# Routed expert tiles: hidden rows computed token-major from the weights in place, instead of feature-major from a copied weight block

**Trace summary.** How to read it: one execution, slowest core, us unless ns; L and a number is a source line. 1 busy time by engine, 2 the same in 40 slices (tenths; PEclk the granted TensorE clock), 3 DMA queues, 4 the chain that set the end, 5 groups by cost and what they waited for, 6 DMA issues and landing times. The chain is left out here.

```text
span 887.3 us, 20542 instructions
## 1 busy us (share of the span) xinstructions
PE 824.1 (93%) x7936; PEld 352.7 (40%) x7936; DVE 725.8 (82%) x929; ACT 682.4 (77%) x1338; POOL 184.1 (21%) x360
## 2 busy tenths in 40 slices
PE   4398899999999999999999999999999999799997
PEld 2133122222223322222332222233223399799997
DVE  5698899999999999999999999998983045554445
ACT  2385799999998999999789999978999822444442
POOL 5064200000003100000410000131007514310175
PEclk9599899999999999999999999999999999999999
DMA  4743831202132020213201020300001120122235
GB/s 136 132 118 85 247 69 37 59 5 59 29 91 57 8 59 5 59 34 81 42 5 42 5 41 23 81 6 5 6 6 31 52 60 1 34 76 61 69 104 146
DMA packets 60241, 50.25 MB, mean 57 GB/s; under 512 B 11793, under 2 KB 49777, under 8 KB 60145
## 3 DMA queue, kind: packets, MB, share of 16 engines
q1 hardware_dynamic: 58096, 44.74, 21.1%
q0 software_dynamic: 2048, 4.20, 1.7%
HBM read 29.38 MB, written 19.14 MB: 55 GB/s over the span
## 5 line engine op out<-in xcount | busy, mean ns | idle before, releaser
L1214 DVE TENSOR_REDUCE neg_max<-ps 128x1 f32<-128x1024 f32 x512 | 586.7, 1212 | 23.2 <-PE ps L916 22.5
L767 ACT ACTIVATE probs<-ps 128x512 f32<-128x512 f32 x1024 | 554.1, 597 | 35.4 <-PE ps L930 22.4
L974 PE MATMUL ps<-probs,v_aug 128*32 128x256 f32 x4096 | 327.7, 392 | 12.3 <-ACT o_rows L811 5.9
L916 PE MATMUL ps<-k_aug,q_aug 48*128 48x512 bf16 x1024 | 308.4, 386 | 21.8 <-DMA k_aug<-k_parts 15.0
L930 PE MATMUL ps<-q_aug,k_aug 51*128 51x512 bf16 x1024 | 308.1, 384 | 1.4 <-DVE max_parts L1236 1.0
L974 PEld LDWEIGHTS ps<-probs,v_aug 128*32 128x32 f32 x4096 | 81.1, 108 | 221.6 <-issue 118.8
L930 PEld LDWEIGHTS ps<-q_aug,k_aug 51*128 51x128 bf16 x1024 | 61.3, 94 | 207.1 <-ACT probs L767 175.2
L1393 DVE TENSOR_TENSOR probs<-probs,ps 128x384 f32<-128x384 f32 x78 | 43.1, 553 | 102.0 <-ACT probs L825 40.2
L825 ACT ACTIVATE probs<-ps 128x384 f32<-128x384 f32 x78 | 38.2, 491 | 59.1 <-PE ps L1086 39.6
L916 PEld LDWEIGHTS ps<-k_aug,q_aug 48*128 48x128 bf16 x1024 | 57.6, 94 | 45.3 <-DVE neg_max L1214 28.3
L1099 PE MATMUL ps<-probs,q_aug 128*128 128x128 f32 x552 | 69.4, 275 | 2.9 <-DVE q_aug L1406 2.8
(11 more groups left out here) (120 smaller groups left out, 405.6 us busy)
## 6 DMA issues: line engine op xcount, KB each, us to landing
q_parts<-probs SPq DMA_DIRECT2D x24, 128.0 KB, 2.3
k_parts<-probs SPq DMA_DIRECT2D x24, 128.0 KB, 2.3
q_aug<-q_parts SPq DMA_DIRECT2D x32, 96.0 KB
k_aug<-k_parts SPq DMA_DIRECT2D x32, 96.0 KB
probs<-x_sorted SPq DMA_DIRECT2D x46, 64.0 KB
y_sorted<-probs SPq DMA_DIRECT2D x46, 64.0 KB
w<-L_ffn_w_eDF SPq DMA_DIRECT2D x2, 1408.0 KB, 8.3
x_sorted<-zeros SPq DMA_DIRECT2D x7, 384.0 KB, 2.8
```

The costliest lines, as they stand in the source:

```text
L767: act.activation(probs[:, n % 2, head_at(n, p), :], ps[:, ring_bank("scores", n, p), :], ACT.Exp).then_inc(exp_done, 1)
L916: mm = pe.matmul(ps[:, tr_bank(w) + half, :], q_aug[rows, g % NG, pair, t * P:(t + 1) * P], k_aug[rows, g % NG, pair, half * CH:(half + 1) ...
L974: mm = pe.matmul(ps[32 * j:32 * j + 32, ACC, queries], v_aug[:, g % 2, t, j, :], probs[:, n % 2, j, queries], start=(t == 0 and part == 0) ...
L1214: dve.tensor_reduce(neg_max[:, w // UNITS % 2, u:u + 1], ps[:, tr_bank(w):tr_bank(w) + 2, :], mybir.AxisListType.XY, ALU.max, negate=True) ...
```

**Timings so far.**

| what | value |
|---|---|
| profiled execution / its span | 889.13 us / 887.3 us |
| TensorE busy, matmuls (weight loads) | 824.1 us, 93% (352.7 us, 40%) |
| VectorE / ScalarE / GpSimd busy | 82% / 77% / 21% |
| 780 to 860 us alone: TensorE matmuls / VectorE / ScalarE busy | 79.72 / 39.99 / 35.40 us of 80 |
| granted clock of TensorE in that stretch | 1.00 of full speed |
| last output matmuls (L1109), start and length | 879.95 us, 2.42 us |
| last gather (L685) issued on GpSimd; last add on VectorE (L1416) | 880.83 us; 883.56 us, 0.69 us |

**Computes.**

```python
# a = 4096 tokens, D = 128, F = 352, E = 8, top-1
routed_in_EaD = gates_Ea[:, :, None] * x_aD[None, :, :]
mid_EaF = silu(einsum('ead,edf->eaf', routed_in_EaD, w1_eDF)) * einsum('ead,edf->eaf', routed_in_EaD, w3_eDF)
routed_out_EaD = einsum('eaf,efd->ead', mid_EaF, w2_eFD)
shared_aD = silu(x_aD @ ws1_DF) * (x_aD @ ws3_DF) @ ws2_FD
out_aD = shared_aD + routed_out_EaD.sum(axis=0)
```

**Patch.** For routed tiles the roles of the two operands are exchanged: the transposed tokens (128 columns) are the stationary operand and the expert's 352 columns of w1, then of w3, stream past them straight from `w13`, addressed by TensorE's register. The hidden rows then have tokens on the partitions. SiLU and the product work on 352 columns instead of 384. Since the output matmul needs features on the partitions, TensorE transposes the product in three chunks (`turn_g`, into bank 5 of PSUM), and VectorE copies the 384 columns to SBUF (`keep_gT`). The weight copy on VectorE, its buffers and its semaphore are gone. Per step TensorE issues the token transpose of tile u+1, the hidden matmuls of u, the three transposes of u-1 and the outputs of u-2. Shared tiles are as before.

```diff
--- before.py
+++ after.py
@@ -163,8 +163,7 @@
         xs_sb = piece(2 * P, P)
         y_sb = piece(4 * P, P)
         silu_sb = piece(6 * P, FC * P)
-        w13_copy = q_aug[:].rearrange("p a h s -> p (a h s)").bitcast(F32)[:, 0:2 * 2 * F].rearrange(
-            "p (r n) -> p r n", r=2)
+        g_sb = piece(6 * P + 2 * FC * P, F)
         gT_sb = piece(6 * P + 2 * FC * P + 2 * F, FC * P, 3)
         zeros = sb("zeros", [P, P], F32)
         not_before = sb("not_before", [P, P], BF16)
@@ -305,7 +304,8 @@
         h3_done = sem("h3_done")
         silu_done = sem("silu_done")
         h_read = sem("h_read")
-        w13_copied = sem("w13_copied")
+        gT_psum = sem("gT_psum")
+        gT_ready = sem("gT_ready")
         y_psum = sem("y_psum")
         y_added = sem("y_added")
         y_copied = sem("y_copied")
@@ -819,10 +819,10 @@
                     act.wait_ge(h3_done, AT["routed", j - 2] + 1)
                 act.activation(xT_sb[:, j % 2, :], ps[:, 4, 0:P], ACT.Copy).then_inc(ffn_x_ready, 1)
 
-            def silu(u):
+            def silu(u, n):
                 act.wait_ge(h1_done, u + 1)
                 silu_buffer_free(act, u)
-                act.activation(silu_sb[:, u % 2, :], ps[:, u % 2, 0:FC * P], ACT.Silu).then_inc(silu_done, 1)
+                act.activation(silu_sb[:, u % 2, 0:n], ps[:, u % 2, 0:n], ACT.Silu).then_inc(silu_done, 1)
 
             def keep_y(u, j):
                 act.wait_ge(y_psum, u + 1)
@@ -842,7 +842,7 @@
                 if u + 1 < TILES and STREAM[u + 1][0] == "routed":
                     place_routed(STREAM[u + 1][1])
                 if u < TILES:
-                    silu(u)
+                    silu(u, FC * P if STREAM[u][0] == "shared" else F)
                 if u >= 2 and STREAM[u - 2][0] == "routed":
                     keep_y(u - 2, STREAM[u - 2][1])
 
@@ -1092,18 +1092,28 @@
                 p = u % 2
                 pe.wait_ge(ffn_x_ready, j + 1)
                 silu_buffer_free(pe, u)
-                pe.wait_ge(w13_copied, j + 1)
                 for k, done in enumerate((h1_done, h3_done)):
-                    for c in range(FC):
-                        f = k * F + min(c * P, F - P)
-                        mm = pe.matmul(ps[:, 2 * k + p, c * P:(c + 1) * P], w13_copy[:, j % 2, f:f + P], xT_sb[:, j % 2, :],
-                                       start=True, stop=True)
-                    mm.then_inc(done, 1)
+                    pe.matmul(ps[:, 2 * k + p, 0:F], xT_sb[:, j % 2, :], w13[:, k * F:][:, bass.ds(expert[j] * (2 * F), F)],
+                              start=True, stop=True).then_inc(done, 1)
+
+            def turn_g(u, j):
+
+                pe.wait_ge(h_read, u + 1)
+                if j >= 1:
+                    pe.wait_ge(gT_ready, j)
+                for c in range(FC):
+                    f = min(c * P, F - P)
+                    mm = pe.transpose(ps[:, 5, c * P:(c + 1) * P], g_sb[:, j % 2, f:f + P], ident[:])
+                mm.then_inc(gT_psum, 1)
 
             def outputs(u, kind, i):
 
-                pe.wait_ge(h_read, u + 1)
-                col = E * FC * D if kind == "shared" else expert.pop(i) * (FC * D)
+                if kind == "shared":
+                    pe.wait_ge(h_read, u + 1)
+                    col = E * FC * D
+                else:
+                    pe.wait_ge(gT_ready, i + 1)
+                    col = expert.pop(i) * (FC * D)
                 y_bank_free(pe, u)
                 for c in range(FC):
                     mm = pe.matmul(ps[:, 6 + u % 2, 0:D], gT_sb[:, u % 3, c * P:(c + 1) * P],
@@ -1135,6 +1145,8 @@
                         hidden_shared(u, i)
                     else:
                         hidden_routed(u, i)
+                if 1 <= u <= TILES and STREAM[u - 1][0] == "routed":
+                    turn_g(u - 1, STREAM[u - 1][1])
                 if u == 2:
                     pe.wait_ge(acc_copied, HALVES)
                 if u >= 2:
@@ -1384,7 +1396,7 @@
                     if w < ALL_UNITS:
                         row_max(0, w + 1)
 
-            def gate_hidden(u):
+            def gate_shared(u):
 
                 dve.wait_ge(silu_done, u + 1)
                 dve.wait_ge(h3_done, u + 1)
@@ -1393,17 +1405,20 @@
                 dve.tensor_tensor(gT_sb[:, u % 3, :], silu_sb[:, u % 2, :], ps[:, 2 + u % 2, 0:FC * P], ALU.mult
                                   ).then_inc(h_read, 1)
 
-            def copy_weights(j):
-
-                if j in FIRST_SLOT:
-                    dve.wait_ge(table_ready, FIRST_SLOT.index(j) + 1)
-                expert = dve.value_load(tile_expert[0:1, j:j + 1], min_val=0, max_val=E - 1)
-                if j == 0:
-                    dve.wait_ge(st_done, ALL_STEPS * HG)
-                    dve.wait_ge(ffn_w_loaded, 16 * 11)
+            def gate_routed(u, j):
+
+                dve.wait_ge(silu_done, u + 1)
+                dve.wait_ge(h3_done, u + 1)
                 if j >= 2:
-                    dve.wait_ge(h3_done, AT["routed", j - 2] + 1)
-                dve.tensor_copy(w13_copy[:, j % 2, :], w13[:, bass.ds(expert * (2 * F), 2 * F)]).then_inc(w13_copied, 1)
+                    dve.wait_ge(gT_psum, j - 1)
+                dve.tensor_tensor(g_sb[:, j % 2, :], silu_sb[:, u % 2, 0:F], ps[:, 2 + u % 2, 0:F], ALU.mult
+                                  ).then_inc(h_read, 1)
+
+            def keep_gT(u, j):
+
+                dve.wait_ge(gT_psum, j + 1)
+                dve.wait_ge(y_psum, u - 2)
+                dve.tensor_copy(gT_sb[:, u % 3, :], ps[:, 5, 0:FC * P]).then_inc(gT_ready, 1)
 
             def add_shared(u, t):
                 dve.wait_ge(y_psum, u + 1)
@@ -1419,10 +1434,14 @@
             dve.wait_ge(consts, 6)
             attention()
             for u in range(TILES + 2):
-                if u + 1 < TILES and STREAM[u + 1][0] == "routed":
-                    copy_weights(STREAM[u + 1][1])
                 if u < TILES:
-                    gate_hidden(u)
+                    kind, i = STREAM[u]
+                    if kind == "shared":
+                        gate_shared(u)
+                    else:
+                        gate_routed(u, i)
+                if 1 <= u <= TILES and STREAM[u - 1][0] == "routed":
+                    keep_gT(u - 1, STREAM[u - 1][1])
                 if u >= 2 and STREAM[u - 2][0] == "shared":
                     add_shared(u - 2, STREAM[u - 2][1])
                 if u == INVERT_LAST:
```

**After the run.** Change in run time: +0.59%.

The changed kernel takes 895.58 us (median of 11 runs, 893.38 to 897.75), the kernel before 889.13 beside it (887.32 to 894.8): ratio 1.0059, 95% interval 1.004 to 1.0079, so 5.2 us slower with 3.6 to 7.0 as the interval; the two medians alone lie 6.45 us apart, inside it. The profiled execution took 898.72 us with a span of 896.8. That one and the profiled one of before (889.13 us) are not an average pair: the attention part, whose code the change leaves alone, ended 3.90 us later in it (first shared tile at 709.06 us, before at 705.16), and 2.5 of that had come by its first matmuls at L930 (96.1 us, before 93.6). Over 28 executions of the changed kernel and 24 of the kernel before the mean granted clock is 0.978 for both, which points to this execution and not to the change; no run tests it.

A forecast was written before the change was run, and what follows sets the result against it. TensorE's own instructions were taken to bind the routed tiles: 0.18 us more per tile, 8.3 over 46, less 3 from early waits, moves TensorE's end 5.3; less 0.8 slack, the end moves about 4.5, to 893.5 us (range 889.8 to 898).

The forecast's parts named there:

- TensorE's loss: End of TensorE's work: it moves 5.3 us later, from dearer routed tiles less the early wait given back.
- the slack taken off at the end: End of the kernel: some 0.8 us slack of TensorE, so the end moves by about 4.5 us, not 5.3.
- What binds: Routed tiles: TensorE's own instructions set the 2.12 us pace; relieving half-idle VectorE of the weight copy brings nothing in steady state.
- The wide matmuls: Hidden matmuls of a routed tile: 12 instructions become four of 352 columns, 1.34 us becomes 1.19, 0.15 saved.
- The transposes: Gated tile of each routed tile: three new TensorE transposes at 0.11 us each add 0.33 us.
- The way that was named for a faster outcome: Routed tiles: no 5 ns between wide matmuls, transposes at half cost, tile about 0.02 us cheaper, 886 us; faster had chance 0.08.
- The early stalls: Two early routed tiles: waits of 1.39 us each for the weight copy behind VectorE's routing work go, about 3 us back.
- The sum: 46 routed tiles: net 0.18 us per tile adds 8.3 us on TensorE, against about 3 us given back early.
- The tail: End of the kernel: GpSimd's chain of 32 gathers, ending about as late as TensorE, moves by about 3 us.

**Why the prediction was right, and where a step missed.**

The forecast was slower, 893.5 us with a range of 889.8 to 898; 895.58 was measured, and a ratio of 1.0059 where 893.5 / 889.02 = 1.005 was forecast. The main cause is that TensorE, the engine that sets the pace of the 46 routed tiles, got 0.33 us of transposes per tile and was relieved of only 0.15. Two terms were off in size, TensorE's loss (5.3 us forecast, 3.6 measured) and the slack taken off at the end (0.8, measured none), and the two errors partly cancel.

- **What binds.** TensorE's instruction sum was said to be the tile time. It was: 2.12 us before, 2.29 to 2.30 now, both equal to the sum of starts, and in the changed kernel TensorE was busy 80.00 of 80 us from 780 to 860, at a granted clock of 1.00. VectorE, relieved of a 0.53 us copy and given one of 0.55, changed nothing in the steady state.
- **The wide matmuls.** Twelve instructions of 128 columns (1.34 us) for four of 352 were estimated at 1.19 us from the durations of 512 and 128 columns; measured 1.19. Streaming the larger operand saves little, because 4 x 352 = 1,408 columns pass instead of 12 x 128 = 1,536.
- **The transposes.** Estimated at 0.33 us per tile, measured 0.33 in the changed kernel. With the three transposes alone added to the kernel before, its tile went from 2.12 to 2.45 us and the kernel to 906.95 us, ratio 1.0184. With one transpose instead of three, the changed kernel took 888.22 us, ratio 0.9981. The way that was named for a faster outcome, transposes at half the cost and a time of 886 us, didn't come. The Trainium skill, "TensorE: Matmul & The Clock Gate", Part 4: PE-mode transpose, says that a transpose lands in PSUM and needs a copy by VectorE afterwards, and gives about 275 ns for one in a kernel. The trace agrees on both: 273 ns each and a 0.55 us copy; but in a row they follow each other at 0.11 us, and that distance is the price.
- **The early stalls.** About 3 us were to come back in tiles that waited for the weight copy. With that copy left out of the kernel before, it took 887.83 us, ratio 0.997, 2.7 us less. In the changed kernel the first four distances shrank from 12.10 to 9.56 us. Against its own steady pace (1.96 + 3 x 2.29 = 8.83) it still loses 0.73, where the kernel before lost 12.10 - 8.48 = 3.62; the difference is 2.9. What is left is a wait of the transposes for VectorE's product, behind the same routing work. One of the two waits of 1.39 us was not for routing work, as the prediction had it, but almost wholly for a slow copy: that one lasted 1.82 us, the median of the 46 is 0.53, while GpSimd ran a multiplication of 1.90 us. Two rows of the kernel before:
```profile
763.85 1.90 POOL L643 TENSOR_TENSOR attn<-v_tok,gate 128x1024 f32<-128x1024 f32 x1 [18.22 <-DVE gate L1316]
...
764.31 1.82 DVE L1406 COPY q_aug<-w 128x704 f32 x1 [0.54 <-issue]
```

The kernel before with the transposes added shows the same pair, 1.90 and 1.82 us. The Trainium skill, "GPSIMD Engine Reference", Specifications, says that the two engines share their SBUF interface and contend in VectorE's two-port modes; these rows fit it, though no run moved GpSimd's multiplication away.
- **The sum.** 0.18 x 46 = 8.3 less 3 gave 5.3 for TensorE. Measured in the profiled pair, from the first routed tile to the last: +6.1 - 2.5 = 3.6, so this term was sized about 1.7 us too large. Some 1.0 of that is that the kernel before averages 2.146 us per tile past the first five, not 2.12: three of its distances are 2.35 to 2.40 us, where the token transpose waited for the DMA that loads its tokens (804.53 us is one, 828.21 and 851.87 are the others). In the changed kernel one distance of 2.36 is left, and no such wait. A row of the kernel before:
```profile
804.53 0.14 PEld L1068 LDWEIGHTS ps<-ident,probs 128*128 128x128 f32 x1 [0.25 <-DMA probs<-x_sorted]
```
- **The tail: this step missed.** The prediction had the chain of 32 gathers, which fetch the routed rows back, run through after a start that moves by 3 us. In the two profiled executions GpSimd issued the first gather at 839.71 and at 848.27 us, 8.56 later; 3.90 of that lie in attention, which ended later in this execution, and 1.57 in a stretch of unchanged work just ahead of the routed tiles where the granted clock fell to 0.57 in one of the two only. So the start moved by 3.1. But the gathers no longer run through: the last eight wait 2.84 us for the stores of the last routed tiles. The last of them was issued at 880.83 and at 890.37 us, which is 9.54 - 3.90 - 1.57 = 4.1 us, and the end of the span moved by 4.0. TensorE's last output matmuls ended at 882.37 and at 891.70, which is 3.9 us later on the same count, where 5.3 was forecast. The forecast took off 0.8 us of slack of TensorE; none of it was used up, as from the end of these matmuls to VectorE's last addition 1.19 us passed before and 1.20 now. So the forecast of 4.5 us came near by some luck: 1.4 too much for TensorE, 0.8 too much taken off.

A rival fell: that the longer chain from the product over the transposes and VectorE's copy to the output matmul costs the time. With the copy in it doubled (+0.58 us per tile) the kernel took 901.3 us, ratio 1.0109, only 0.10 us more per tile: the chain, a loop over two tiles, had about 0.5 us to spare. And with the transposes added to the kernel before, where no copy hangs on them, the tile grew by the same 0.33 us that TensorE spends on them.

**What to carry to other kernels.**

Where TensorE binds, exchanging the operands of a matmul is to be priced by columns streamed and by the transposes that the new layout asks for; here 128 columns saved per tile stood against three transposes of 128 columns. A dynamic copy on a half-idle engine was free in the steady state here (2.12 us per tile with and without it), and its price lay where that engine had other work queued or the copy itself ran slowly. When work is taken off the binding engine, check how far the next chain is behind: two transposes less gave 0.12 us per tile and not 0.22.

**What the runs showed of the hardware.**

- An f32 transpose of 128 x 128 costs TensorE as much of its time (0.11 us) as one of the two instructions of an f32 matmul of that size, so half as much as the matmul; an f32 instruction of 352 columns takes 1.19 / 4 = 0.30 us.
- From the end of VectorE's copy, for whose signal the transposes wait, to the next tile's hidden matmuls at least 1.61 us passed over twenty tiles of the kernel with the doubled copy, though the TensorE instructions in between fill only 0.33 + 0.67 + 0.11 = 1.11 us. With one transpose instead of three, 0.89 us of TensorE instructions lay in between, and yet the shortest time was 1.65. In both kernels the hidden matmuls often start later than 0.11 us after the token transpose, up to 0.28 and 0.39 us. That TensorE's queue needs this time between the wait and those matmuls, with the register reads among them, fits; which of its steps it is was not tried, and the cause stays open.
- Executions differ by more than the effects looked for: in the 24 runs of the kernel before on one chip, 887.07 to 894.54 us, those with a mean granted clock of 0.974 to 0.977 took 891.5 us or more, those with 0.981 and above 889.8 us or less.
